# Graph attention with layer norm on eight cores: entity sums folded by GpSimd, last scaling by ScalarE, fillers split, slots of the loop rearranged

### What is the reference?

```python
Wh = item_embs @ W                      # (4096, 64) @ (64, 64); item_embs is x
We = entity_embs @ W
scores = (Wh @ a1)[:, None] + (We @ a2)[None, :]
e = jnp.where(scores > 0, scores, 0.2 * scores)
e = jnp.where(adj > 0, e, -9e15)        # adj: 4096 x 4096, about 0.05% ones
attention = softmax(e, axis=1)
h = elu(attention @ entity_embs + item_embs)
out = layernorm(x + h)                  # over the 64 features, eps 1e-5
```

### What does the change do?

The tuples that place steps are set anew, the 24 small fillers become 12 ahead of the first `count_all` and 8 behind it. The walls of the second load are built in turn 0 of VectorE's loop, behind the first z, and its levels are counted in turn 2 of TensorE's loop. VectorE takes 15 of the m_wall tiles instead of 12. The sum of the entities over the 8 columns of blocks is folded by GpSimd in three additions from a copy that ScalarE makes; ScalarE does the last scaling. A wait of GpSimd on VectorE's m_wall is gone.

```diff
-BY_DVE = (4, 0, 0, 1, 3, 0, 1, 3)
-WALL_AT = (-1, -1, 2, 3, 6, 9, 10, 12)
-COUNT_AT = (-1, 0, 3, 3, 6, 9, 11, 12)
-REACH_AT_PE = (-2, 0, 3, 12)
-REACH_AT_DVE = (-2, 0, 4, 14)
-REACHED_BEFORE = (-2, 1, 4, 13)
-LOW_BEFORE = (-2, 2, 5, 14)
-LEV_AT = (-2, 2, 5, 13)
-MAX_AT = (0, 3, 6, 16)
-QUAD_AT = (0, 3, 8, 10, 16, 19, 21, 24)
+BY_DVE = (4, 3, 1, 0, 3, 0, 4, 0)
+WALL_AT = (-1, 0, 2, 3, 6, 8, 9, 11)
+COUNT_AT = (-1, 2, 3, 3, 6, 8, 10, 11)
+REACH_AT_PE = (-2, -1, 3, 11)
+REACH_AT_DVE = (-2, 0, 4, 12)
+REACHED_BEFORE = (-2, 1, 4, 12)
+LOW_BEFORE = (-2, 2, 5, 13)
+LEV_AT = (-2, 2, 5, 12)
+MAX_AT = (0, 3, 7, 16)
+QUAD_AT = (0, 4, 8, 9, 16, 20, 23, 26)
...
-LEVELS_SLOT = (0, 1, 1, 1, 1, 2, 2, 4, 5, 5, 7, 7, 8, 8, 8, 9, 9, 10, 10, 10)
-COLS_AT = (-2, 3, 6, 22)
-RESCALE_AFTER = (-2, 3, 8, 31)
-COPY_AFTER = (5, 9, 18)
-TURN_AT = (7, 16, 23)
-TAKE_AT = (10, 18, 27)
+LEVELS_SLOT = (0, 1, 1, 1, 2, 2, 2, 4, 6, 6, 6, 6, 7, 7, 8, 8, 8, 9, 9, 9)
+COLS_AT = (-2, 3, 7, 18)
+RESCALE_AFTER = (-2, 3, 8, 29)
+COPY_AFTER = (4, 10, 22)
+TURN_AT = (6, 16, 24)
+TAKE_AT = (15, 18, 31)
 ENT_AT = -2
-ENT_SUM_AT = 4
-BARE_AT = 26
-UNIFORM_AFTER = 31
-SCALE_AFTER = (19, 23, 11)
-X_LESS_AT = 26
+BARE_AT = 21
+UNIFORM_AFTER = 25
+SCALE_AFTER = (22, 17, 29)
+X_LESS_AT = 31
...
+ENT_COPY_AT = 3
+ENT_FOLD_AT = 4
 FILL = 2
-FILL_SMALL = 24
+FILL_LEVELS = 12
+FILL_SMALL = 8
...
+                if t == ENT_FOLD_AT:
+                    for n in range(3):
+                        half = N_I >> n + 1
+                        pool.wait_ge(ent_folded, n + 1)
+                        nc.gpsimd.tensor_tensor(ent_fold[:, 0:half] if n < 2 else ent_sum[:, 0:F], ent_fold[:, 0:half],
+                                                ent_fold[:, half:2 * half], ALU.add).then_inc(ent_folded if n < 2 else ent_sum_made, 1)
...
-                    pool.wait_ge(m_wall_made, walls_added(t))
...
-                if t == ENT_SUM_AT:
-                    dve.wait_ge(ent_sum_mm, 1)
-                    nc.vector.tensor_reduce(ent_sum[:, 0:F], turned[:, :].rearrange("p (t f) -> p f t", f=F), AX_X,
-                                            ALU.add).then_inc(ent_sum_made, 1)
...
-            dve.wait_ge(acc_made, G - 1)
-            dve.wait_ge(rescale_made, G - 1)
-            nc.vector.tensor_tensor(scaled[:, :, :], acc[:, :, :], rescale[:, G - 1, :].unsqueeze(2).to_broadcast([P, CH, FE]),
-                                    ALU.mult).then_inc(last_scaled, 1)
...
+                if t == ENT_COPY_AT:
+                    act.wait_ge(ent_sum_mm, 1)
+                    nc.scalar.copy(ent_fold[:, :], turned[:, :]).then_inc(ent_folded, 1)
...
-                    if 2 <= g < G - 1 and t == SCALE_AFTER[g - 1]:
+                    if g >= 2 and t == SCALE_AFTER[g - 1]:
                         scale_sums(g)
...
             warm(FILL)
+            warm_small(FILL_LEVELS)
             count_all(0)
             warm_small(FILL_SMALL)
             count_levels(0)
```

More of the change, by code:

```diff
@@ L143, in gat_layernorm @@
         ent_sum = sb("ent_sum", [P, FE], F32)
+        ent_fold = sb("ent_fold", [P, N_I], F32)
         xr = sb("xr", [P, CH, F], F32)
@@ L228, in gat_layernorm @@
         ent_sum_made = sem("ent_sum_made")
+        ent_folded = sem("ent_folded")
         walls_made = sem("walls_made")
@@ L271, in gat_layernorm @@
         y_out_by_pool = sem("y_out_by_pool")
-        last_scaled = sem("last_scaled")
         end_copied = sem("end_copied")
@@ L321, in _ @@
                                             ALU.mult).then_inc(uniform_made, 1)
-            pool.wait_ge(last_scaled, 1)
+            pool.wait_ge(scaled_made, (G - 2) * CH)
             pool.wait_ge(uniform_made, 1)
@@ L833, in turn_sums @@
                 if g == 0:
-                    pe.wait_ge(ent_sum_made, 2)
+                    pe.wait_ge(ent_folded, 1)
                 else:
```

### What did one profiled run look like?

The page is one execution under the profiler, slowest core; times in us unless marked ns, Lnnn a source line. Parts: engine busy times, 40 slices in busy tenths (PEclk is TensorE's granted clock), DMA queues, the critical chain, the costliest instruction groups (busy, mean ns, idle before and its releaser), DMA issues.

```text
span 67.4 us, 950 instructions; the slowest of 8 cores (65.8 to 67.4 us)
## 1 busy us (share of the span) xinstructions
PE 55.7 (83%) x246; PEld 21.7 (32%) x246; DVE 52.7 (78%) x125; ACT 44.5 (66%) x116; POOL 32.6 (48%) x39
## 2 busy tenths in 40 slices
PE   2947990999995999999999799999999999993000
PEld 1324210266322243334343253322234135561000
DVE  2046459782299996998999994999999999979850
ACT  3400606190985997999995979648959999915220
POOL 5006990000000007999996990089999990212200
PEclk9999999757999999999999999999999999999955
DMA  0889999999999999999962000000000000000001
GB/s 0 166 162 181 225 161 146 129 156 153 168 144 182 153 170 146 182 168 173 156 109 58 20 0 0 0 0 0 0 5 10 0 0 0 0 0 0 27 12 44
DMA packets 2470, 5.74 MB, mean 85 GB/s; under 512 B 352, under 2 KB 1120, under 8 KB 2464
## 3 DMA queue, kind: packets, MB, share of 16 engines
q0 software_dynamic: 1152, 4.19, 40.8%
q1 hardware_dynamic: 1168, 1.34, 9.0%
q10 hardware_dynamic: 144, 0.13, 0.7%
HBM read 9.73 MB, written 0.13 MB: 146 GB/s over the span
## 4 chain that ended last, share of the span: by engine, by line
PE 36%; DVE 22%; issue 13%; DMA 10%; POOL 7%; ACT 5%; SPq 2%; DVEq 1%; POOLq 0%; ACTq 0%
PE numer L805 16%; DMA ent<-ent_rows 10%; POOL m_wall L314 7%; PE numer L826 6%; DVE m_wall L402 5%; DVE z L493 5%; ACT prob L654 3%; PE absent L760 3%; PE top L727 2%; PE numer L699 2%; DVE ent_wa L345 2%; DVE s L351 2%; DVE m_row L370 1%; SPq L284 1%; PE numer L703 1%
## 5 line engine op out<-in xcount | busy, mean ns | idle before, releaser
L314 POOL TENSOR_TENSOR m_wall<-m_row,wall 128x512 bf16<-128x512 bf16 x20 | 25.1, 1290 | 19.8 <-DVE m_row L378 15.6
L805 PE MATMUL numer<-prob,ent 128*65 128x512 f32 x52 | 24.9, 600 | 0.5 <-ACT prob L654 0.5
L654 ACT ACTIVATE prob<-z,s_bias 128x512 f32<-128x512 f32 x26 | 18.0, 718 | 3.7 <-DVE z L493 3.7
L493 DVE SCALAR_TENSOR_TENSOR z<-s1p,s_kink,m_wall 128x512 f32<-128x512 f32 x26 | 18.5, 740 | 1.1 <-POOL m_wall L314 1.0
L582 ACT ACTIVATE thermo<-steps_row,s_next 128x128 bf16<-128x128 bf16 x30 | 9.9, 390 | 2.0 <-DVE s_next L439 2.0
L805 PEld LDWEIGHTS numer<-prob,ent 128*65 128x65 f32 x52 | 6.2, 137 | 11.0 <-ACT prob L654 6.4
L760 PE MATMUL absent<-wall,thermo 128*128 128x512 bf16 x32 | 8.2, 384 | 0.0
L709 PE MATMUL turned<-ent,ones 128*128 128x512 f32 x8 | 5.8, 856 | 1.4 <-DMA ent<-ent_rows 1.4
L359 DVE TENSOR_SCALAR wall<-adj 128x2048 bf16<-128x2048 bf16 x8 | 5.8, 729 | 1.3 <-DMA adj<-adj_t 1.3
L345 DVE TENSOR_TENSOR ent_wa<-ent,aux 128x256 f32<-128x256 f32 (+3 forms) x5 | 2.9, 579 | 4.5 <-DMA ent<-ent_rows 2.4
L304 POOL DMA_DIRECT2D adj<-adj_t x8 | 4.4, 595 | 4.0 <-DMA ent<-ent_rows 4.0
(11 more groups left out here) (112 smaller groups left out, 60.2 us busy)
## 6 DMA issues: line engine op xcount, KB each, us to landing
adj<-adj_t POOLq DMA_DIRECT2D x8, 512.0 KB, 17.0
ent<-ent_rows SPq DMA_DIRECT2D x1, 325.0 KB, 6.7
ent<-ent_rows SPq DMA_DIRECT2D x1, 260.0 KB, 4.5
ent<-ent_rows SPq DMA_DIRECT2D x1, 195.0 KB, 6.7
ent<-ent_rows ACTq DMA_DIRECT2D x1, 130.0 KB, 2.1
ent<-ent_rows SPq DMA_DIRECT2D x1, 130.0 KB, 4.0
xt<-x_t SPq DMA_DIRECT2D x1, 128.0 KB, 6.6
xr<-x_rows SPq DMA_DIRECT2D x1, 128.0 KB, 2.0
```

What stands on the lines that cost most here:

```text
L314: nc.gpsimd.tensor_tensor(m_wall[:, t % YR, :], m_row[:, g % 2, :], tile_of(wall, t), ALU.add).then_inc(m_wall_by_pool, 1)
L493: nc.vector.scalar_tensor_tensor(out=z[:, t % ZR, :], in0=s1p[:, :], scalar=s2_kink[:, t:t + 1], in1=m_wall[:, t % YR, :], op0=ALU.max, op ...
L654: nc.scalar.activation(prob[:, t, :], z[:, t % ZR, :], ACT.Exp, bias=s2_bias[:, t:t + 1]).then_inc(prob_made, 1)
L805: mm = nc.tensor.matmul(numer[g % 2][0:FE, :], ent[:, t, :], prob[:, t, :], start=t == START[g], stop=t == START[g + 1] - 1, skip_group_ch ...
```

### How fast was the old version?

| | |
|---|---|
| time, 3 runs | 69.17, 69.98, 70.96 us; median 69.98 |
| the profiled execution | 69.17 us, span 67.4 us on core 1, the slowest |
| spans of cores 0 to 7 | 65.9, 67.4, 66.0, 66.9, 65.9, 66.8, 65.8, 66.7 us |
| mean granted clock of cores 0, 1, 3, 5 | 0.971, 0.948, 0.991, 0.967 |
| busy on core 1 | TensorE (PE) 55.7, VectorE (DVE) 52.7, ScalarE (ACT) 44.5, GpSimd (POOL) 32.6 us |
| the 24 small fillers | 0.86 us on core 0, 1.44 us on core 1 |
| entity sum on VectorE (L498); last scaling on VectorE (L508) | 0.68 us; 0.41 us |
| one m_wall tile on GpSimd (L314); three in one instruction on VectorE (L402) | 1.29 us; 0.96 us |

### Faster or slower?

The kernel now needs 1.9% more time.

The changed kernel takes 71.27 us (median of 20 runs, 70.07 to 72.35) beside 70.21 us of the kernel before (20 runs). The ratio is 1.0192, with a 95% interval of 1.0147 to 1.0237: about 1.3 us slower. Ratios, mean spans and counts of mean clocks leave out slower executions, those with one die behind the other at a lower clock or with a time over 1.5% above the fastest of the same kernel, so medians and ratios don't divide exactly.

The account below looks back on a forecast made before the run. TensorE was taken to bound the kernel from the first sums on. First full sums 0.9 us late after the fillers' gain, some 0.8 absorbed by later idle time, net 0 to +0.5 us: 70.1 us, range 69.0 to 71.3.

Parts of the forecast that it names:

- the order of events: Core 0: second group's count behind the first sums; reached from 20.39 to about 21.5 us, first full sums 21.72 to about 22.9.
- the clock: A longer idle TensorE near 18 to 22 us may be granted half clock, which would cost 1 to 2 us.
- the slack: Behind the late first full sums, TensorE's two later waits and 0.3 us near 22.4 absorb some 0.8 us.
- The gain at the start: Core 0, up to the first row maximum: about 0.4 us from moved walls, about 0.3 from fillers, together 0.7 us.
- The lighter VectorE and the other slots: VectorE sheds 0.68 and 0.41 us, takes three more tiles for 0.96; GpSimd gets folds; neither sets the end.
- The path that was named as the other side: Second group's delay hidden, late loads decide the slowest core, their 1 us and the fillers come through whole: about 68.5 us.

### Why the prediction missed: the order of events came out, the clock and the slack did not

The prediction forecast 70.1 us in a range of 69.0 to 71.3, with a net effect of 0 to +0.5 us. Measured were 71.27 us, just inside the end of that range, beside 70.21, and a loss of about 1.3 us (ratio 1.0192, 1.0147 to 1.0237). So the change is clearly slower, and the effect was put too low.

**The main cause.** The second group's levels are counted on TensorE behind both halves of the first sums, instead of in TensorE's idle stretch ahead of them. The walls they are counted from are now made by VectorE behind the first z, until 20.21 us on core 0, so they could hardly be counted earlier either. ScalarE's `reached`, made from that count, stands in front of the second exponential and waits 1.37 us for it. So the first full sums start 6.25 us after the first row maximum (VectorE's first `m_row`) instead of 4.75. The emptied stretch in turn lets TensorE's clock drop to half on about half of the cores. With the second load alone put back (its walls and its count where they were) and all the rest of the change kept, the kernel took 70.61 us beside 70.52 before, ratio 0.9998 (0.9957 to 1.004); the changed kernel has 1.0192. With that load alone moved in the kernel before, the stretch was 6.24 us and four of eight cores had the low clock; that kernel took 71.72 us, ratio 1.0217 (0.9968 to 1.0466).

**Right: what the move does to the order.** It was said that the count would come behind the first sums, that `reached` would go from 20.39 to about 21.5 us and the first full sums from 21.72 to about 22.9 on core 0, not counting the fillers. That puts the first full sums 6.3 us behind the first row maximum. They went to 21.48 and 22.82, and 6.25 us was measured.

**The gain at the start: 0.4 us, and not where it was looked for.** 0.7 us was reckoned on core 0: 0.4 from the walls that no longer stand ahead of the first row maximum, and 0.3 from fewer and earlier fillers. Measured was 0.4: the first row maximum starts at 16.57 instead of 16.97 us. The fillers gave about what was said: the first count starts at 13.93 instead of 14.20 us, and the last input of the row maximum, the second matmul of top, comes 0.26 us earlier. (The count's weight load then stood 0.26 us for the first load's walls, so still fewer fillers would have given no more.) The walls gave only 0.14. The prediction counted the time from the end of that matmul to the end of the walls. But with nothing in its way the row maximum still starts 0.22 us behind the matmul (16.35 and 16.57 us), so of the 0.36 us before (16.61 and 16.97) only 0.14 could be won.

**Failed: the slack behind it.** TensorE's later idle time, two waits of 0.36 and 0.17 us and 0.3 us near 22.4, was to absorb 0.8 us. On an undisturbed core it absorbed nothing. With the second load alone moved, the end came 44.16 us after the first full sums, for 44.18 before, and both waits were there in full, 0.36 and 0.17 us on all eight cores. TensorE waits in them for exponentials of ScalarE, and these came later by as much as the sums did. The 0.3 us near 22.4 is no idle time: TensorE was busy 3.28 of the 3.28 us from 21.72 to 25.00 us. Only a core whose later loads land late can hide a part: the stretch is 43.69 to 43.80 us on the eight cores of the changed kernel, and 43.81 to 44.62 with the second load put back.

**Overlooked: 0.4 us from the rest of the change.** The lighter VectorE and the other slots were put at nothing. In the changed kernel the stretch from the first full sums to the end is 43.78 us on core 0, 0.4 less than before. This is not slack used up, as it is 43.8 with the second load put back too, on the cores without a late load. It isn't a saved wait either: from the first full sums to the last row of sums (21.72 to 57.96 us before, 22.82 to 58.68 after) TensorE was idle 0.69 us before and 0.66 after, as a new wait of 0.58 us at 35.03 us stands for the old ones (VectorE builds walls and one tile of m_wall, 1.37 us, ahead of a z). TensorE's own busy time there fell from 35.55 to 35.20 us. Which of the edits brings that stays open. So core 0, at full clock from 12 to 26 us in both, ends 0.7 us later, 66.6 for 65.9: 0.4 earlier at the first row maximum, 1.5 more to the first full sums, 0.4 less behind them. The prediction's sum had 0.1 for it: 0.9 late, 0.8 absorbed.

**Failed: the clock was left out of the sum.** It stood as a risk of 1 to 2 us beside the forecast. In the changed kernel's profile, four of eight cores ran at half clock from about 20 to 23.5 us: the count took 1.91 us instead of 1.03, the stretch to the first full sums 7.27 to 7.55 us instead of 6.25, and those cores ended at 67.4 to 68.0 us instead of 66.5 to 66.7. As the slowest of eight cores makes the time, a drop that hits every second core is nearly always in it. With small matmuls on constants put into the idle stretches, no core of 16 dropped there, and on one chip the ratio fell from 1.018 (1.0111 to 1.0249) to 1.0121 (1.0057 to 1.0184), about 0.4 us. These intervals overlap, so the size is rough. By the Trainium skill, "TensorE: Matmul & The Clock Gate", Part 1, the gate knows two levels, and activity is what releases it. The trace agrees: the granted clock of core 1 is 0.50 from 20 to 22 us, that of the cores without a drop is 1.00, and filling the idle time kept it at 1.00.

The 0.7 us of an undisturbed core and these 0.4 us make 1.1 of the measured 1.3, whose interval begins at 1.0; the rest is not accounted for.

**The path that was named as the other side.** Late loads were to decide the slowest core, so that the earlier first maximum came through whole, for about 68.5 us. The cost in front of the first maximum is real: with the second load put back, one core's first maximum waited for that load's walls until 18.14 us, though its own last input was done at 16.88. But what the change gets from it, 0.14 us on core 0 and about 1 us on such a core, is less than the 1.5 us that it pays right behind.

### What carries over to other kernels?

A step moved out of the way of one engine's critical instruction takes with it the steps of other engines that wait for it: follow it to the next engine that stands in order behind it. A later wait is slack only if what the engine waits for doesn't come later too: here both waits stayed as they were, 0.36 and 0.17 us, with the start 1.5 us late. Work done in an idle stretch is doubly cheap, as it costs nothing and here kept TensorE's clock up; before moving it out, ask what else would fill that stretch. Where the slowest of eight cores makes the time, a drop that strikes a core in every second case belongs in the sum and not beside it. The walls behind the first z with a count split around the first sums were not tried.

### What did the runs show of the hardware?

- The clock fell after a stretch of little work, but not on every core with one: with the second load put back, core 2's TensorE worked 0.65 of 2 us from 18 to 20 us and stayed at 1.00; in the changed kernel core 3 did the same and the clock was 0.57 on average from 20 to 24 us. Of the 1.4 us between cores 0 and 3 of the changed kernel (66.6 and 68.0 us), 1.15 are this drop and 0.23 a later first row maximum.
- A low clock early delays all that follows. In the kernel with the walls early and the count still late, a core at half clock from 12 to 18 us started its first row maximum at 19.83 us, the others at 16.57 to 18.64, and ended at 69.9 us, the others at 67.6 to 68.6.
- The same addition of one m_wall tile on VectorE took 0.41 us at 19.19 us, when GpSimd was idle, and 1.37 us at 31.90 us, when GpSimd added tiles as well. By the Trainium skill, "SBUF — State Buffer", "Who interferes with whom", a tensor_tensor of VectorE with both inputs in SBUF contends with GpSimd's reads. The trace agrees: the difference of 0.96 us is less than one GpSimd tile, which took 1.34 us there (five in 6.69 us), as if the addition had waited for most of one.
